# A layer of graph attention with residual norm on one core: every second block of a stretch brought in by column quarters and transposed by VectorE

## The edit

- For 24 blocks (15, 17, ... 61: every second block of the rounds) the four column quarters of x are loaded a second time, into 4 x 32 partitions (xq), in pieces of 256 bytes, one block ahead. VectorE transposes these in 32x32 squares, two instructions per step, straight into xT. TensorE's four transposes and ScalarE's copy of those steps are left out. The steps use MdX, Md with its rows in the order that this gives.
- VectorE's transposes for step s+1 stand behind its residual of step s-1.
- Block 0 of x is loaded ahead of src and of the wait for U; TensorE waits for Md at the first gradient, not before the first transposes; the small weights are computed in another order (C*ETA is folded in earlier).
- One empty place more ahead of softmax phase 9, and one place more per round at which phases may stand.
- In the last rounds, two steps with one normalise at two places instead of two steps at one place.
- The scatter of the last chunk waits for the store counter tile by tile.
- Some small tiles share memory.

```diff
+            if m == 0 and b + 1 in quarters:
+                order.append(("X", b + 1))
...
+    first = done["step"] // STEPS + 1
+    for b in range(first + 1 - first % 2, first + CHUNKS - 2, 2):
+        quarters[b] = len(quarters)
...
         dense(); q(0); after(); q(11, last)
+        if late:
+            d(1, 1); normalise(1)
...
-        dense(); e(6, z); after(); q(6)
+        dense(); middle(); e(6, z); after(); q(6)
...
-                   [("M", g, 3), ("M", g, 4)], [], [("M", g, 5), ("M", g, 6)], [], [("M", g, 7)], [("M", g, 8)],
+                   [("M", g, 3), ("M", g, 4)], [], [("M", g, 5), ("M", g, 6)], [], [("M", g, 7)], [("M", g, 8)], [],
...
-        if i > CHUNKS:
-            d(2, 2)
+        if late:
+            d(1, 1); normalise(1)
...
+            def load_quarters(b):
+                k = QUARTERS[b]
+                free(sp, xq_sb, BT * k)
+                rows = x[block_base(b):block_base(b) + BN, :].rearrange("(j n) d -> j n d", j=32)
+                for u in range(4):
+                    sp.dma_start(xq[u * 32:(u + 1) * 32, :, :, :].rearrange("j q t c -> j (q t) c"), rows[:, :, u * F:(u + 1) * F]
+                                 ).then_inc(xq_in, 16)
...
+            load_x(0)
+            sp.dma_start(src_i[:Q, :], src.rearrange("(q c) -> q c", q=Q)).then_inc(s_in, 16)
+            sp.wait_ge(u_in, 16 * HALVES)
...
+                if n == 0:
+                    pe.wait_ge(w_dve, 16)
+                quartered = n // STEPS in QUARTERS
+                if quartered:
+                    pe.wait_ge(w_dve, 25)
+                    pe.wait_ge(xq_sb, BT * QUARTERS[n // STEPS] + 2 * (n % STEPS) + 2)
+                else:
+                    pe.wait_ge(t_sb, T["D", n] + 1)
...
-                    if b * STEPS + m < NSTEPS:
+                    if b * STEPS + m < NSTEPS and b not in QUARTERS:
                         copy_x(b * STEPS + m)
...
+            def transpose_quarters(n):
+                b, m = divmod(n, STEPS)
+                if m == 0:
+                    dve.wait_ge(xq_in, 64 * (QUARTERS[b] + 1))
+                dve.wait_ge(y_ps, Y["D", n - XT] + 1)
+                for u in range(2):
+                    dve.transpose(xT[n % XT][:, u, :, :].rearrange("p h (j q) -> p h q j", q=4),
+                                  xq[:, :, 2 * m + u, :].rearrange("p q (h i) -> p h q i", h=HALVES)).then_inc(xq_sb, 1)
...
                     if 0 <= n < NSTEPS:
                         residual(n)
+                    if (n + 2) // STEPS in QUARTERS:
+                        transpose_quarters(n + 2)
```

More of the change, by code:

```diff
@@ L71, in schedule @@
 def schedule():
-    order, places = [], {}
+    order, places, quarters = [], {}, {}
     tiles = deque()
@@ L149, in q, with middle @@
                 order.append(("P", c, ph))
+        def middle():
+            if mid:
+                order.extend(mid.pop(0))
         def after():
             normalise(1)
-            if mid:
-                order.extend(mid.pop(0))
+            middle()
         def dense():
             d(1, 0)
-        last = p - 1
+        last, late = p - 1, i > CHUNKS
         if 0 <= p + 1 < CHUNKS and (p + 1) % GC:
@@ L195, in schedule @@
         order.append(("G", k))
-    return order, places
-ORDER, PLACES = schedule()
+    return order, places, quarters
+ORDER, PLACES, QUARTERS = schedule()
 def stages():
@@ L238, in t_steps @@
     for it in ORDER:
-        if it[0] == "D" and it[1] * STEPS + it[2] < NSTEPS:
+        if it[0] == "D" and it[1] * STEPS + it[2] < NSTEPS and it[1] not in QUARTERS:
             number["D", it[1] * STEPS + it[2]] = n
@@ L275, in build @@
         eps = sb("eps", [P, 1])
[L276 to L279, removed]
         U_sb = sb("U_sb", [P, HALVES, F])
-        UT = sb("UT", [F, HALVES, P])
         Mh = sb("Mh", [P, HALVES, D])
         Md = sb("Md", [P, HALVES, D])
+        MdX = sb("MdX", [P, HALVES, D])
         G2 = sb("G2", [P, D])
@@ L290, in build @@
         xs = [sb(f"xs{s}", [P, BT, D]) for s in range(XSLOTS)]
+        xq = sb("xq", [P, 4, BT, F])
         xT = [sb(f"xT{s}", [P, 2, HALVES, P]) for s in range(XT)]
@@ L306, in build @@
         Ac = [sb(f"Ac{s}", [P, HC]) for s in range(2)]
-        part_sum = sb("part_sum", [P, HC])
         carry = sb("carry", [P, 1])
@@ L312, in build @@
         out_idx = sb("out_idx", [P, TILES], i32)
-        need_f = sb("need_f", [1, CHUNKS])
-        need_i = sb("need_i", [1, CHUNKS], i32)
+        need_i = sb("need_i", [1, CHUNKS - 1 + CT], i32)
         estats = [sb(f"estats{s}", [P, CT, 6]) for s in range(2)]
@@ L327, in build @@
         LS = sb("LS", [KT, 2, P])
-        amax = sb("amax", [KT, P])
-        f0 = sb("f0", [KT, P])
         fm = sb("fm", [KT, P + 1])
@@ L334, in build @@
         rT = LS[:, 0, :]
-        ABC = sb("ABC", [KT, 3, P])
+        ABC = xe[:, 0:3, :]
+        amax, f0 = xe[:, 0, :], xe[:, 1, :]
         fpen = sb("fpen", [1, K, TURN])
@@ L339, in build @@
         tmul = sb("tmul", [1, K, TURN])
-        tval = sb("tval", [1, K, TURN])
+        tval = fval
         trun = sb("trun", [1, K, TURN])
@@ L350, in build @@
         xt_flat = xeT[:, 2:2 + RING, :, :].rearrange("p r h n -> p (r h n)")
+        UT = part(XS[:, :, :, :].rearrange("p s t d -> p (s t d)"), 0, D)[:F, :].rearrange("f (h n) -> f h n", h=HALVES)
         zst_flat = Zst[:, :, :, :].rearrange("p r a n -> p (r a n)")
@@ L399, in build @@
         count = part(prod_flat, 292, PIECES)[:Q, :]
+        need_f = part(prod_flat, 320, CHUNKS - 1 + CT)[0:1, :]
+        iota_e = part(prod_flat, 376, PIECES + 1, i32)
+        iota_p = part(prod_flat, 386, 1, i32)
+        col16 = part(prod_flat, 388, 2, i32)
+        colf = part(prod_flat, 392, 1)
         stop = part(prod_flat, 300, PIECES)[:Q, :]
@@ L435, in build @@
         normed_dve = sem("normed_dve")
+        xq_in = sem("xq_in")
+        xq_sb = sem("xq_sb")
         out_done = [sem(f"out_done{s}") for s in range(XSLOTS + EXTRA)]
@@ L498, in _ @@
             sp.dma_start(dst_i[0:Q - 1, EQ:EQ + 1], dst.rearrange("(q c) -> q c", q=Q)[1:Q, 0:1], allow_slow_non_contiguous=True).then_inc(i_in, 16)
-            sp.dma_start(src_i[:Q, :], src.rearrange("(q c) -> q c", q=Q)).then_inc(s_in, 16)
-            sp.wait_ge(u_in, 16 * HALVES)
             def load_x(b):
@@ L536, in spill @@
                                  ).then_inc(spill_out[i % RING], 16)
+            load_x(0)
+            sp.dma_start(src_i[:Q, :], src.rearrange("(q c) -> q c", q=Q)).then_inc(s_in, 16)
+            sp.wait_ge(u_in, 16 * HALVES)
             for it in ORDER:
-                if it[0] == "L":
+                if it[0] == "L" and it[1] > 0:
+                    if it[1] == 2:
+                        sp.wait_ge(x_in[PLACES[0][0]], 16)
                     load_x(it[1])
+                elif it[0] == "X":
+                    load_quarters(it[1])
                 elif it[0] == "S":
@@ L559, in _ @@
                                          ).then_inc(next_in, 16)
-                        v = dstc[0:1, CHUNK:CHUNK + CHUNKS]
-                        v = bass.AP(v.tensor, v.offset, [[1, 1], [CHUNK, CHUNKS]], runtime_checks=v.runtime_checks)
-                        sp.dma_start(need_f[:, :], v, allow_slow_non_contiguous=True).then_inc(need_in, 16)
+                        v = dstc[0:1, CHUNK:CHUNK + 1]
+                        for first, step, size, at in ((CHUNK, CHUNK, CHUNKS - 1, 0), (SLOTS - (CT - 1) * P, P, CT, CHUNKS - 1)):
+                            ends_of = bass.AP(v.tensor, v.offset + first - CHUNK, [[1, 1], [step, size]],
+                                              runtime_checks=v.runtime_checks)
+                            sp.dma_start(need_f[:, at:at + size], ends_of, allow_slow_non_contiguous=True).then_inc(need_in, 16)
                 elif it[0] == "N":
@@ L667, in _ @@
                     pool.wait_ge(enormed, CT * (i + 1))
-                need = pool.value_load(need_i[0:1, i:i + 1], min_val=1, max_val=NBLOCKS)
-                pool.wait_ge(dense_done, need)
-                pool.sem_inc(gate, 1)
+                tiles_need = [pool.value_load(need_i[0:1, i + u:i + u + 1], min_val=1, max_val=NBLOCKS)
+                              for u in range(CT if i == CHUNKS - 1 else 1)]
                 for u in range(CT):
                     t = i * CT + u
+                    if u < len(tiles_need):
+                        pool.wait_ge(dense_done, tiles_need[u])
+                        pool.sem_inc(gate, 1)
                     rows = stage(s)[:, u, :] if i < KEEP else XD[:, i % RING, u, :]
@@ L689, in _ @@
                 mm.then_inc(w_pe, 1)
-            pe.wait_ge(w_act, 2)
+            pe.wait_ge(w_act, 3)
             for a in range(HALVES):
@@ L700, in _ @@
             tr.then_inc(w_pe, 1)
-            pe.wait_ge(w_dve, 15)
+            pe.wait_ge(w_dve, 14)
             pe.wait_ge(w_act, 4)
@@ L710, in _ @@
                 mm.then_inc(w_pe, 1)
-            pe.wait_ge(w_dve, 17)
             def x_transposes(b, m):
```

(58 more changed lines are left out.)

## What the kernel has to compute

```python
N, D, K, R = 100000, 256, 4, 16; ETA, LAM, C = 0.5, 0.1, 0.5
ZU = einsum('nd,kdr->knr', Z, U)
logits = (ZU[:, src] * ZU[:, dst]).sum(-1) / sqrt(R)
alpha = softmax of logits over the edges of one dst
agg = segment_sum(alpha[..., None] * ZU[:, src], dst)
ssa = einsum('k,knr,kdr->nd', softmax(head_w), agg, U)
Z_half = (1 - C) * Z + C * ssa
residual = Z_half - (Z_half @ Dmat.T) @ Dmat
y = relu(Z_half + ETA * (residual @ Dmat) - ETA * LAM)
out = layernorm(x + y)          # with Z = x
```

## Where the time went without the edit

| what | value |
|---|---|
| median of 3 runs | 1420.98 us (1418.19 to 1422.32) |
| profiled execution, its span | 1416.67 us, 1414.9 us |
| busy share PE, DVE, ACT, POOL | 95%, 74%, 64%, 44% |
| 300 to 900 us: PE busy | 197.69 + 197.04 + 196.46 of 600 us |
| 300 to 900 us: DVE busy | 154.35 + 153.42 + 155.55 of 600 us |
| 300 to 900 us: DMA share of 16 engines | 0.64, 0.65, 0.64 |
| 1150 to 1250 us: DMA share | 0.99 |
| load of one 1 MB block, issue to landing | 8.1 us (median of 83) |
| two loads of U, 32 KB each, in 64-byte pieces | 3.8 us |
| Md finished by VectorE | 18.0 us after the start |
| last block's store waited for, end of span | 1392.0 to 1396.0, 1414.9 us |

### Profiler output for the unedited kernel

One profiled execution on the slowest core, in us unless ns is written; L12 is line 12 of the kernel. 1 busy time (PEld: TensorE's weight loads), 2 busy tenths in 40 slices (PEclk: granted clock), 3 DMA queues, 4 the chain that ended last, 5 costly groups with the idle time before them and its releaser, 6 DMA issues.

```text
span 1414.9 us, 24235 instructions
## 1 busy us (share of the span) xinstructions
PE 1346.9 (95%) x7632; PEld 1106.4 (78%) x7632; DVE 1041.2 (74%) x3444; ACT 909.4 (64%) x1861; POOL 624.5 (44%) x667
## 2 busy tenths in 40 slices
PE   7999999999999999999999999999998989999993
PEld 5877878787887877877878788787777778888883
DVE  6985655677778777787787877877788777777773
ACT  2654676666666666666666666666665657777773
POOL 5000665324343443444435434354237776566423
PEclk8999999999999999999999999999999999999997
DMA  5354876755665766657657666576568989999833
GB/s 187 149 179 150 302 253 221 240 190 199 220 237 192 236 228 226 237 208 248 233 189 250 213 222 226 194 249 219 197 231 311 386 322 417 409 399 369 292 146 147
DMA packets 93704, 343.87 MB, mean 243 GB/s; under 512 B 16877, under 2 KB 39492, under 8 KB 68744
## 3 DMA queue, kind: packets, MB, share of 16 engines
q1 hardware_dynamic: 58536, 247.71, 47.6%
q0 software_dynamic: 33840, 94.54, 19.9%
q10 hardware_dynamic: 1200, 0.07, 0.1%
HBM read 195.43 MB, written 149.84 MB: 244 GB/s over the span
## 4 chain that ended last, share of the span: by engine, by line
PE 82%; DVE 7%; DMA 4%; ACT 2%; issue 2%; SPq 1%; POOL 1%; POOLq 0%; DVEq 0%; ACTq 0%
PE bank L732 42%; PE bank L722 11%; PE bank L772 9%; PE bank L755 6%; PE bank L748 6%; PE bank L779 3%; PE bank L762 3%; DMA xs<-in_x 1%; DVE stats L1084 1%; PE bank L817 1%; DVE part_sum L1203 1%; DVE xs L1079 1%; DMA XD<-in_x,dst_idx 1%; DMA outc<-XD 1%; ACT L916 1%
## 5 line engine op out<-in xcount | busy, mean ns | idle before, releaser
L732 PE MATMUL bank<-Md,xT 128*128 128x256 f32 x3128 | 747.6, 382 | 12.0 <-ACT xT L872 12.0
L732 PEld LDWEIGHTS bank<-Md,xT 128*128 128x128 f32 x3128 | 567.9, 192 | 77.0 <-ACT xT L872 15.3
L885 ACT ACTIVATE xs<-xs,nmr,rstd 128x256 f32<-128x256 f32 x663 | 380.2, 592 | 43.8 <-DVE nmr L1103 43.8
L636 POOL DMA_INDIRECT XD<-in_x,dst_idx x196 | 189.3, 966 | 407.9 <-DMA outc<-XD 360.1
L1079 DVE SCALAR_TENSOR_TENSOR xs<-bank,xs 128x512 f32<-128x512 f32 x335 | 230.9, 689 | 187.5 <-PE bank L732 186.0
L872 ACT ACTIVATE xT<-bank 128x512 f32<-128x512 f32 x391 | 230.0, 588 | 154.7 <-PE bank L722 153.7
L629 POOL DMA_INDIRECT XS<-in_x,src_idx x196 | 193.8, 989 | 190.1 <-DVE dst_idx L1057 105.5
L1084 DVE BATCH_NORM_STATS2 stats<-xs 128x6 f32<-128x256 f32 x670 | 240.9, 401 | 0.0
L722 PE MATMUL bank<-ident,xs 128*128 128x128 f32 x1340 | 205.9, 277 | 4.0 <-DMA xs<-in_x 4.0
L722 PEld LDWEIGHTS bank<-ident,xs 128*128 128x128 f32 x1340 | 159.5, 142 | 39.3 <-issue 24.3
L772 PE MATMUL bank<-Mh,xeT 128*128 128x256 f32 x784 | 185.3, 381 | 0.0
(11 more groups left out here) (174 smaller groups left out, 1208.8 us busy)
## 6 DMA issues: line engine op xcount, KB each, us to landing
xs<-in_x SPq DMA_DIRECT2D x83, 1024.0 KB, 8.1
out<-xs SPq DMA_DIRECT2D x83, 1024.0 KB, 5.4
outc<-XD SPq DMA_DIRECT2D x39, 512.0 KB, 8.3
xeT<-in_x SPq DMA_DIRECT2D x14, 1024.0 KB, 13.8
out<-xeT SPq DMA_DIRECT2D x14, 1024.0 KB, 7.1
XS<-outc POOLq DMA_DIRECT2D x25, 512.0 KB, 10.3
BC<-tab SPq DMA_DIRECT2D x196, 64.0 KB
xeT<-outc POOLq DMA_DIRECT2D x14, 512.0 KB, 12.0
```

The source lines that it names most:

```text
L636: pool.indirect_dma_start(out=XD[:, r, u, :], out_offset=None, in_=x[:, :], in_offset=bass.IndirectOffsetOnAxis(ap=dst_idx[:, t:t + 1], ax ...
L732: mm = pe.matmul(ps[Y_BANK[y % NY]][:, u * D:(u + 1) * D], xT[n % XT][:, u, h, :], Md[:, h, :], start=h == 0, stop=h == HALVES - 1)
L885: act.activation(v, v, ACT.Identity, bias=nmr[par][:, t:t + 1], scale=rstd[par][:, t:t + 1]).then_inc(normed, 1)
```

## On the chip

The kernel now needs 6.3% more time.

The changed kernel took 1509.57 us (median of 4 runs, 1502.51 to 1512.63) against 1419.6 us of the kernel before: 1.0626 times as long, 95% interval 1.0597 to 1.0656. It is about 90 us slower. The profiled execution has a span of 1510.8 us, against 1414.9 us before.

A forecast was written before the change was run, and what follows sets the result against it. TensorE was taken to bound the kernel in the rounds, so its dropped instructions count almost in full: 1421 - 42 + 14 - 7 - 3 - 2 = 1381 us, with some slack 1384 us, range 1360 to 1424.

The forecast's parts named there:

- The gain that should have stood against it: In 24 blocks of four steps, TensorE drops 96 groups of four transposes at 0.44 us: 42 us less.
- Some slack for 24 MB more: Quarter loads add 24 MB to DMA engines busy to 0.64; slack takes the sum from 1381 to 1384 us.
- The way to a slower kernel that I named: Quarters land later than their three steps, some 15 us; VectorE stands, 4 us per block, near 1450 us; slower: chance 0.16.
- Take off 14 us for VectorE: In the rounds, 79 us of transposes bring VectorE near 89% busy; TensorE waits for it at places, costing 14 us.
- 7 + 3 + 2 us: Smaller gains: later softmax phase 9 saves some 7 us, earlier first block about 3, last chunk's early tiles maybe 2.

The follow-up runs named there:

- The rest alone: The changed kernel with no quartered blocks, so neither quarter loads nor VectorE transposes, all other edits kept: 1416.47 us, 0.9987 times the kernel before.

## Looking back

### Why the prediction was wrong

The main cause of the slower kernel is the second load of x by quarters. With all VectorE transposes kept and 23 of the 24 blocks' loads left out the kernel took 1419.7 us, with the loads 1509.6 us: 90 us. The gain that should have stood against it did not come either: 1419.7 us, against 1416.5 us with neither loads nor VectorE transposes.

- **"Some slack for 24 MB more": the term that failed most.** The sum held 3 us for the loads, since the DMA engines were busy to 0.64 only; they cost 90. It had no term at all for VectorE standing in order until they land. VectorE stood so for 66.8 us. With the loads issued two steps earlier 4.4 us of this were left, and the kernel took 1450.7 us, 59 us less. How much of the 59 us is the wait stays open, because the loads' issues also fell from 274 to 116 us of the SP queue.
- **The price of the loads without VectorE's transposes** is smaller, 61.5 us, and was taken apart against 1416.5 us: the same bytes in runs of 8 KB that nobody waits for, 1449.8 us (33 more); in pieces of 256 bytes, 1466.0 us (16 more); with VectorE waiting for them, 1478.0 us (12 more). The last two steps are known to about 10 us each. The 28 us that are missing to 90 are there only with both the loads and the transposes; no run splits them.
- **What the mean share of the DMA engines hid** is a loop with little slack: a finished chunk's store, GpSimd's gather into the slot that it frees, TensorE's transposes of what was gathered. With runs of 8 KB that nobody waits for, TensorE waited 19.2 us for these gathers between 200 and 1100 us, against 0.2 us without the loads, and the stores landed in 10.7 us at the median, against 8.5. In the changed kernel it waited 9.0 us for them, and longer for VectorE. Loads through another queue did not help (1455.6 us), and a queue held for 8.0 us per block with next to no bytes cost nothing (1416.6 us). The page before had a sign of this loop: GpSimd's gathers already stood 360.1 us in all until these stores had landed (busy time, mean of one, idle time before and what ended most of it):

```profile
L636 POOL DMA_INDIRECT XD<-in_x,dst_idx x196 | 189.3, 966 | 407.9 <-DMA outc<-XD 360.1
```

- The Trainium skill, in "DMA: Bandwidth & Descriptors", section "Issuing engines are not separate DMA queues", says that transfers run on the same 16 DMA engines whichever engine starts them, and that a second issuer saves issuing time only. The runs agree: 1455.6 us through ScalarE's queue, 1449.8 us through SP's.
- **Small pieces.** DMA queue time, by the page's shares of 16 engines: 47.8% of 1420.5 us without the loads (10,864 us of engine time), 55.8% of 1447.4 us with 8 KB runs (12,922), 57.8% of 1467.4 us with 256-byte pieces (13,570). The same bytes cost 2,706 against 2,058 us, 1.31 times. Issuing got slower by more: 286 against 69 us of the SP queue in these two runs. The Trainium skill, in "DMA: Bandwidth & Descriptors", section "Why small descriptors are slow (HBM only)", counts 11 cycles for a piece of 256 bytes, 3 of them overhead; an estimate from that page is 11/8 = 1.38 times the bare transfer, and the measured 1.31 is near it.
- **The way to a slower kernel that I named was the right one, with a sum that does not come out.** Quarters that land later than their three steps, with VectorE standing in order, I put at 4 us in each of 24 blocks and 1450 us; but 24 x 4 = 96 us on top of 1384 is 1480. The wait itself was smaller, 2.8 us per block (66.8 us, in 20 blocks), and the kernel slower. I gave this way too small a chance: a load of 1 MB already took 8.1 us to land before, in long runs, and the time from the quarters' issue to their first transpose was 17.6 us at the median, in place of the 15 that I allowed.
- **"Take off 14 us for VectorE": its own work was sized rightly, what TensorE loses by it was not.** I put the 192 transposes at 79 us. Without the loads VectorE's busy time rose by 81.8 us (1041.3 to 1123.1), 3.4 us per quartered block where I had 3.3, and it was busy for 87% of the time from 300 to 900 us, near the 89% that I forecast. But the transposes of a block all fall into four steps. In these VectorE was busy for 92% of 19.2 us, and in the four that follow for 81% of 17.3 us. With neither loads nor transposes both took 18.2 us, so nothing is gained over the two. TensorE waited 34 us for VectorE from 200 to 1100 us, in softmax and sums, in place of 6, and its own busy time fell by 33 us (1349.8 to 1317.1), not 42. I did see that VectorE would come close to full at places, but priced it by its mean.
- **"7 + 3 + 2 us" for the rest: the 7 came in the rounds and did not show in the whole.** The rest alone took 1416.5 us, 0.9987 of before (0.9972 to 1.0003). Its 40 rounds (one edge chunk and four dense steps each) took 727.1 us in place of 733.5, mostly because a round with the late softmax phase took 19.1 us in place of 19.8. But the rounds began 6.0 us later in its profiled execution, and what follows them took 6.0 us more. At the start the earlier block 0 went ahead of U, whose second load landed after 14.9 us in place of 5.0, and the first gradient began at 24.34 us in place of 20.82 (in the changed kernel, after 12.4 us and at 20.82).
- **The clock was lower where TensorE waited.** In the changed kernel the mean granted clock between 700 and 900 us is 0.94, against 1.00 before, where TensorE hardly waited; the edge pass's 784 matmuls took 399 ns in place of 381. Of the 58 us of transposes that TensorE lost in the records (205.9 to 147.6 us), 34 us came back as slower matmuls: 15 us in the dense pass (747.6 to 564.8 + 197.9 us), 12 us in the edge pass's gradient (185.3 to 197.2 us) and 7 us in its projections (95.3 to 102.1 us). Without the loads, the 784 matmuls took 385 ns. I read the clock as a consequence of the waits; no run holds it apart from them.

### What to carry to other kernels

Before work is moved off the busiest engine, add it to the receiving engine stretch by stretch, not as a mean: here the four steps that held the transposes were at 92% in VectorE, and at up to 97% beside softmax phases, at a mean of 87%. A copy of data that is loaded a second time is priced by the loops that its traffic delays (store, gather, first use), not by the free share of the DMA engines; look for engines that already stand waiting for a transfer. If an engine that works in order must wait for a transfer, place its issue so early that the landing under load fits: here two steps, with the other moment of issue that came with them, were worth 59 us.

### What the runs showed of the hardware that was not expected

- In the changed kernel, with the DMA engines busy to 0.78, a DMA of 1,024 pieces of 256 bytes held the issuing queue for 0.63 to 7.26 us (median 2.2); one of 32 runs of 8 KB in its place held it for 0.42 to 2.15 us (median 0.5).
- Twenty-four loads of 256 bytes each held the queue for 8.0 us, 0.25 us each at the median, and the kernel took 1416.6 us, against 1416.5 us without them.
- VectorE's transpose of 128x256 float32 with both sides strided took 1.09 us for two in a row, against 0.72 us for two statistics of the same size in a row. All 192 together added only 82 us to VectorE's busy time, since neighbours in a row overlap.
